# Weighted gather stages of a graph network: the vector engine's steps in another order, and more one-hot buffers

## What was changed

In each chunk VectorE now does product and scans first, then the pooling (second stage), and then the one-hots. ScalarE's copy and store of the pooled sums go behind those of the gathered sums. The first stage gets `HG` = 6 pairs of one-hot buffers in place of two; the second keeps two.

```diff
             HG = SIDE // HL
+            NB = 2 if pooled else HG
...
-                    low = slots("low", [P, HL, P], BF16)
-                    high = slots("high", [P, HL, HT], BF16)
+                    low = [sb(f"{NAME}_low{b}", [P, HL, P], BF16, c) for b in range(NB)]
+                    high = [sb(f"{NAME}_high{b}", [P, HL, HT], BF16, c) for b in range(NB)]
...
-                            n, b = 2 * HG * i + s * HG + g, (s * HG + g) % 2
+                            n, b = 2 * HG * i + s * HG + g, (s * HG + g) % NB
...
                             k = 2 * i + s
-                            if counts:
-                                count_side(i, s)
-                            if pooled:
-                                pool_side(i, s)
                             at = (k + c0) * L
...
                             last.then_inc(scanned, 1)
+                            if pooled:
+                                pool_side(i, s)
+                            if counts:
+                                count_side(i, s)
...
                                 nc.scalar.copy(pGf[:], prow[:, 1:SIDE + 1, 0:A].rearrange("p j f -> p f j")).then_inc(pturned, 1)
-                                act.wait_ge(pscanned, k + 2)
-                                for half in range(2):
-                                    act.wait_ge(pstored, 32 * k + 16 * half + 16)
-                                    rows = slice(half * SIDE // 2, (half + 1) * SIDE // 2)
-                                    nc.scalar.copy(pS[:].rearrange("p j f -> p f j"), pSf[:, :, rows]).then_inc(ptaken, 1)
...
...
                             nc.scalar.copy(idx[s][:], index[:, bass.ds((2 * i + (s + c0 + 2)) * L, L)]).then_inc(index_ready, 1)
+                            if pooled:
+                                act.wait_ge(pscanned, k + 2)
+                                for half in range(2):
+                                    act.wait_ge(pstored, 32 * k + 16 * half + 16)
+                                    rows = slice(half * SIDE // 2, (half + 1) * SIDE // 2)
+                                    nc.scalar.copy(pS[:].rearrange("p j f -> p f j"), pSf[:, :, rows]).then_inc(ptaken, 1)
...
...
-                        for b in range(2):
+                        for b in range(NB):
                             pe.sem_inc(oh_used, 1)
...
-                                    last = mm(C[:, 0:HT], low[g % 2][:, j, :], high[g % 2][:, j, :],
+                                    last = mm(C[:, 0:HT], low[g % NB][:, j, :], high[g % NB][:, j, :],
```

More of the change, by code:

```diff
@@ L532, in _ @@
                                 nc.scalar.copy(pGf[:], prow[:, 1:SIDE + 1, 0:A].rearrange("p j f -> p f j")).then_inc(pturned, 1)
-                                act.wait_ge(pscanned, k + 2)
-                                for half in range(2):
-                                    act.wait_ge(pstored, 32 * k + 16 * half + 16)
-                                    rows = slice(half * SIDE // 2, (half + 1) * SIDE // 2)
-                                    nc.scalar.copy(pS[:].rearrange("p j f -> p f j"), pSf[:, :, rows]).then_inc(ptaken, 1)
-                                    act.wait_ge(ptaken, 2 * k + half + 2)
-                                    act.dma_start(scan_pool[0:EP, :].rearrange("(p j) f -> p j f", p=P)[:, bass.ds(k * SIDE + half * SIDE // 2, SIDE // 2), :],
-                                                  pS[:]).then_inc(pstored, 16)
                             if kind == "att":
@@ L557, in _ @@
                             nc.scalar.copy(idx[s][:], index[:, bass.ds((2 * i + (s + c0 + 2)) * L, L)]).then_inc(index_ready, 1)
+                            if pooled:
[4 more added lines that the diff above has]
+                                    nc.scalar.copy(pS[:].rearrange("p j f -> p f j"), pSf[:, :, rows]).then_inc(ptaken, 1)
+                                    act.wait_ge(ptaken, 2 * k + half + 2)
+                                    act.dma_start(scan_pool[0:EP, :].rearrange("(p j) f -> p j f", p=P)[:, bass.ds(k * SIDE + half * SIDE // 2, SIDE // 2), :],
+                                                  pS[:]).then_inc(pstored, 16)
                     for s in range(2):
```

## What the kernel has to compute

```python
m = h[src] * e                                     # layer 0: gather, weigh
ft = segment_sum(m, dst, num_segments=12500)       # out = ft @ W.T + b
...
seg_sum = segment_sum(edge_attr, row, num_segments=N)   # layer 1: row = src
seg_max = segment_max(edge_attr, row, num_segments=N)
cnt = segment_sum(ones, row, num_segments=N)
```

## The kernel as it stood

| what | value |
|---|---|
| median of three runs | 17,422.7 us (17,422.27 to 17,423.86) |
| the profiled execution's own time, its span | 17,424.48 us, 17,422.8 us |
| POOL (GpSimd) busy | 12,825.4 us, 74% of the span |
| DVE (VectorE) busy | 7,676.6 us, 44% |
| ACT (ScalarE) busy | 4,275.8 us, 25% |
| PE (TensorE) busy | 4,117.4 us, 24% |
| gathers of the two stages (L344, `wsum_G` and `ahead_rows`) | 2,160 + 1,020 |
| one-hot matmuls (L575) | 6,480, together 568.6 us |

### One profiled run, no edit

One profiled execution on the slowest core, in us unless ns is written; L12 is line 12 of the kernel. 1 busy time (PEld: TensorE's weight loads), 2 busy tenths in 40 slices (PEclk: granted clock), 3 DMA queues, 4 the chain that ended last, 5 costly groups with the idle time before them and its releaser, 6 DMA issues. The chain is left out here.

```text
span 17422.8 us, 124820 instructions
## 1 busy us (share of the span) xinstructions
PE 4117.4 (24%) x27708; PEld 3367.8 (19%) x27708; DVE 7676.6 (44%) x21403; ACT 4275.8 (25%) x11116; POOL 12825.4 (74%) x13464
## 2 busy tenths in 40 slices
PE   1225777767775101111620000000010000000001
PEld 1114656656664100000410000000010000000001
DVE  7887666666664877777311111111131222222223
ACT  0003444444443322323211111111110111111111
POOL 6776777777777777777557777777777777777776
PEclk9999555565555555555555555555555555555555
DMA  2221011011100333333222222222223222222222
GB/s 77 53 50 45 25 28 28 25 28 28 28 25 21 118 111 115 112 108 115 73 60 53 53 53 53 49 53 53 53 47 38 55 55 55 53 52 55 55 55 49
DMA packets 577237, 985.00 MB, mean 57 GB/s; under 512 B 307984, under 2 KB 359921, under 8 KB 541169
## 3 DMA queue, kind: packets, MB, share of 16 engines
q0 software_dynamic: 430432, 388.76, 12.6%
q10 hardware_dynamic: 34560, 436.30, 6.3%
q1 hardware_dynamic: 111760, 155.76, 3.1%
HBM read 458.42 MB, written 521.52 MB: 56 GB/s over the span
## 5 line engine op out<-in xcount | busy, mean ns | idle before, releaser
L344 POOL DMA_INDIRECT rel_G<-rel_table,rel_idx x3240 | 3068.8, 947 | 1204.7 <-issue 987.1
L685 POOL DMA_INDIRECT by_src<-sort_row,sort_place_i x3240 | 3138.2, 969 | 987.5 <-issue 987.5
L344 POOL DMA_INDIRECT att_G<-att_table,att_idx x3240 | 3057.0, 944 | 992.9 <-issue 992.9
L344 POOL DMA_INDIRECT wsum_G<-h_table,wsum_idx x2160 | 2043.6, 946 | 747.7 <-issue 657.6
L828 PE MATMUL pG<-sort_counts,sort_lowTf 128*128 128x98 f32 x6484 | 2168.2, 435 | 0.0
L828 PEld LDWEIGHTS pG<-sort_counts,sort_lowTf 128*128 128x128 f32 x6484 | 1656.1, 313 | 0.0
L494 DVE SCALAR_TENSOR_TENSOR rel_Gf<-rel_Sf,rel_keep_first,rel_Gf 128x64 f32<-128x64 f32 x54 | 18.1, 335 | 3548.4 <-ACT rel_Gf L547 3548.4
L716 DVE TENSOR_TENSOR sort_before<-pS,below_b 128x128 bf16<-128x128 f32 x3242 | 943.0, 291 | 1225.1 <-PE pS L839 1122.7
L575 PE MATMUL wsum_C<-wsum_high,wsum_low 128*128 128x98 bf16 x6480 | 568.6, 283 | 3371.3 <-DVE wsum_high L375 3371.3
L470 DVE TENSOR_TENSOR_SCAN att_near<-att_near,er_in 128x60 f32<-128x60 f32 x54 | 19.1, 354 | 3008.6 <-DMA att_G<-att_table,att_idx 3008.6
L344 POOL DMA_INDIRECT ahead_rows<-h_table,wsum_idx x1020 | 968.1, 949 | 310.8 <-issue 310.8
(11 more groups left out here) (394 smaller groups left out, 13217.7 us busy)
## 6 DMA issues: line engine op xcount, KB each, us to landing
scan_att<-att_S ACTq DMA_DIRECT2D x54, 1980.0 KB, 6.7
scan_wsum<-wsum_S ACTq DMA_DIRECT2D x54, 1920.0 KB, 6.6
scan_pool<-pool_S ACTq DMA_DIRECT2D x72, 1440.0 KB
scan_rel<-rel_S ACTq DMA_DIRECT2D x54, 1920.0 KB, 6.5
pool_row<-by_src SPq DMA_DIRECT2D x36, 1485.0 KB, 6.2
sort_feat<-in_attr SPq DMA_DIRECT2D x54, 960.0 KB
by_src<-sort_row,sort_place_i POOLq DMA_INDIRECT x3240, 2.2
rel_G<-rel_table,rel_idx POOLq DMA_INDIRECT x3240
```

The source lines that it names most:

```text
L344: pool.indirect_dma_start(out=G[s][:, j, :], out_offset=None, in_=table, in_offset=bass.IndirectOffsetOnAxis(ap=idx[s][:, j:j + 1], axis=0 ...
L685: pool.indirect_dma_start(out=by_src, out_offset=bass.IndirectOffsetOnAxis(ap=place_i[s][:, j:j + 1], axis=0), in_=row[s][:, j, :], in_off ...
```

## A guess before measuring

GpSimd's row gathers were taken to bound both weighted stages, so only stage ends change: 17,422.7 us plus 62 us (+34 first stage, +28 second) gives about 17,485 us, range 17,466 to 17,502 us.

## On the chip

About level: a run takes 0.43% more time than it did.

The changed kernel takes 17,498.57 us (median of 8 runs, 17,496.84 to 17,502.21), the kernel before 17,423.2 us (8 runs, 17,422.27 to 17,433.45). That is 75.4 us more, a ratio of 1.0043 with a 95% interval of 1.0032 to 1.0054: slower, by under half a per cent but outside the noise. The profiled execution took 17,498.92 us, its span is 17,497.2 us, 74.4 us more than the span before.

The account below looks back on a forecast made before the run.

Parts of the forecast that it names:

- Nothing to gain inside the loops: Both weighted gather loops: GpSimd waits for VectorE only at stage starts, 90.0 us in all, so earlier-freed buffers shorten nothing.
- The end of the first stage: After the first stage's last scan: six one-hot pairs 43 us, about 49 us in all against 14.7 us, so +34 us.
- The end of the second stage: After the second stage's last scan: pooling 16 us, three one-hot pairs 22 us, rest 5 us; 43 against 15, +28 us.
- Shorten nothing inside the loops: Both weighted loops: earlier buffer return and four more one-hot buffer pairs save no time; the sum has no loop term.
- the way to a faster kernel: Both loops: VectorE's new order eases gather issue, 0.05 us on each stage's 3,180 gathers, 159 us; chance of faster 0.02.
- The steady 0.30 us: Issue time of each GpSimd row gather, beside 0.94 us busy; its steadiness was held to speak against the 159 us gain.

## Looking back

### Why the prediction was right, and which term it lacked

The prediction forecast 17,485 us, slower by 62 us, in a range of 17,466 to 17,502 us; 17,498.57 us were measured, 75.4 us more than before. Both terms of its sum are confirmed; that the time comes near the upper end of the range is the work of a term that the sum lacked.

- **Nothing to gain inside the loops: right.** It held that GpSimd bounds both weighted stages and never waits for VectorE in them, so that freeing a gather buffer earlier and making more one-hot buffers brings nothing. GpSimd waited at stage starts alone, 90.0 us before and 90.2 us after. With two pairs of buffers instead of six in the changed kernel the time was 17,499.55 us against 17,498.57 us.
- **The end of the first stage: right.** Forecast was +34 us for the six pairs of one-hots that now come after the last scan; the traces show +34.2 us (72.5 us in place of 38.3 us until GpSimd gets its next work), and with the one-hots put back ahead of the product in the first stage alone the kernel took 17,464.39 us, 34.2 us less. This is the largest part of the loss and its main cause: work that had been done while the gathers ran now stands after the last of them, where only VectorE and TensorE have anything to do.
- **The end of the second stage: right.** Forecast was +28 us, from the last scan to the next stage; the traces show +28.0 us there (43.4 us in place of 15.4 us), and +25.9 us from the last gather, because VectorE could begin on its rows 2.1 us sooner. Pooling (15.6 us), three pairs of one-hots and the last matmuls follow the scan. ScalarE's copies and stores run only about 5 us short of that: with the one-hots of the second stage put ahead again but pooling left last, the stage's end came only 5 us sooner. With the whole second stage in its old order, the kernel took 33.5 us more than the one before it, the first stage's part alone.
- **"Shorten nothing inside the loops" was taken as "change nothing inside the loops": the missing term.** The sum had 0 us for the second stage's loop; it measured +15.8 us. The prediction looked at the idle time before a gather, which stayed at 0.30 us, and not at the gathers' own length, whose mean in that stage's two groups of gathers went from 948 and 949 ns to 957 and 956 ns. It named as the way to a faster kernel that VectorE's new order eases the gathers, by 0.05 us each or 159 us in all; the coupling is real, but the new order made it worse, and as all stretching in the kernel before came to some 11 us in the second stage and under 1 us in the first, it never had 159 us to give. The steady 0.30 us, with which the prediction argued against it, could not show it: a gather's wait stands in its length. Two comparisons of VectorE, each with both inputs in SBUF, came to lie across the beginning of a gather in nearly every chunk: 70 stretched gathers, 27 us together, in place of 38 with 11 us. With some 0.6 us of needless memsets ahead of the pooling and at the head of each chunk, the changed kernel took 17,474.33 us, 24.2 us less, and with one input of both comparisons moved to PSUM 17,469.37 us (49.1 us above the kernel before on the same chip, in place of 75.4 us). In the latter the pooling's comparison still ran when a gather began in 33 of 36 chunks and stretched none.

The whole: 34.2 + 25.9 us at the two ends and 15.8 us in the loop, less 1.5 us elsewhere, is the 74.4 us between the two spans. Against the forecast of 62 us that is 15.8 us more from the loop, 2.1 us less from the earlier start on the last rows and 1.5 us less elsewhere.

### What to carry to other kernels

Where one engine bounds a loop and a second has slack, put the second engine's independent work ahead of the wait for the bounding engine's last result: in the steady loop the order causes no wait, but whatever stands behind that wait is paid once in full at the end of the loop. Before reordering, ask of each moved piece whether it still depends on the last result; one-hots and pooling here did not. Beside idle times, compare the mean length of the bounding engine's own instructions between stages: in the kernel before, 948 ns in the second stage and 944 ns in the first was the sign of a coupling.

### What the runs showed of the hardware

A gather issued by GpSimd was held up by a VectorE comparison that had both inputs in SBUF and had begun before it. Its length grew to the end of the comparison plus about 0.81 us (0.60 us left: 1.42 us; 0.46 us left: 1.27 us). When the gather had begun first, it took its usual 0.944 us, and the comparison for `wide` 0.66 us in place of 0.65 us. The same comparison with one input in PSUM stretched none, with 0.88 us left. It need not be a comparison: in the kernel before, the small step ahead of the scans (L494, two inputs in SBUF) with 0.16 us left gave 0.98 us, and a split of the indices (L364, one input in SBUF, output in SBUF too) with 0.21 us left gave 1.02 us, both by the same sum. These were a handful of cases, and what makes the split one of them no run shows. The Trainium skill, page "SBUF — State Buffer", section "Who interferes with whom", says that a DVE instruction with two SBUF inputs contends with a GpSimd instruction that reads SBUF, and that the order of issue decides which of the two is blocked. The gathers here take their indices from a tile in SBUF (`wsum_idx`), and those that found a comparison under way agree with it (69 in the changed kernel, 27 us together); of a comparison that began second the traces show 0.01 us of hold-up and not a gather's length.

VectorE's steps after a landing follow each other with fixed lengths, so a collision with the gathers' rhythm is not spread by chance: the comparison for `wide` hit a beginning gather in 35 of 36 chunks in the changed order, in 2 in the old one, and in 19 with the one-hots first and the pooling last. Some 0.6 us of added steps turned 25 us off in a stage of 2,100 gathers.
